# Attention and routed experts on one core: the maxima's transposition moved, one mask product for two blocks, the router's operands exchanged

## The edit

M and MM go to a later place in their group, in all lists. In the body of a batch, C goes from after Q0 and S8 to ahead of S7, and so ahead of Q0. In S0 to S5 the two blocks on the diagonal get their mask by one matmul of 256 columns instead of two of 128; the second score matmul of such a unit is issued with start off. The router's weights, padded with zeros to 32 columns, become the stationary operand, and x1 transposed streams with 128 columns; the four row blocks go to four column groups. That gives logits by expert, which R0 has ScalarE copy out and R1 transposes back. The weights' DMA now waits for the constants.

```diff
 ORDER = [
-    "LX B0 S0 B1 B2 PV1 PV2 B3 S1 M MM V0 LR V1 S2 S3 S4 LD XS B4 "
-    "PV0 B5 B6 OT S5 S6 B7 S7 B8 Q0 QL0 QS0 S8 C XB B9 S9 K0 LW KL0 KS0",
-    "B0 S0 B1 B2 S1 YT0 PV1 PV2 M MM YT1 LD S2 B3 S3 B4 OT S4 B5 "
+    "LX B0 S0 B1 B2 PV1 PV2 B3 S1 V0 LR V1 S2 S3 S4 LD XS B4 M MM "
+    "PV0 B5 B6 OT S5 S6 B7 C S7 B8 Q0 QL0 QS0 S8 XB B9 S9 K0 LW KL0 KS0",
+    "B0 S0 B1 B2 S1 YT0 PV1 PV2 YT1 S2 B3 S3 B4 M MM LD OT S4 B5 "
     "B6 PV0 S5 B7 S6 B8 S7 B9 S8 S9 WO0 WO1 ST LW",
-    "B0 B1 PV1 PV2 M MM B2 RV S0 S1 B3 LD OT LN Q1 QL1 B4 S2 B5 QS1 K1 KL1 S3 S4 PV0 "
+    "B0 B1 PV1 PV2 B2 RV S0 S1 B3 LD OT LN Q1 QL1 B4 S2 M MM B5 QS1 K1 KL1 S3 S4 PV0 "
     "S5 KS1 B6 S6 LW B7 XN0 XN1 B8 S7 B9 S8 R0 S9 R1",
-    "B0 M B1 MM PV1 PV2 S0 B2 S1 B3 RK LD OT S2 S3 LW SC0 B4 B5 PV0 B6 B7 S4 S5 S6 S7 B8 SC1 B9 S8 SC2 S9 SC3",
+    "B0 B1 PV1 PV2 S0 B2 S1 B3 RK M MM LD OT S2 S3 LW SC0 B4 B5 PV0 B6 B7 S4 S5 S6 S7 B8 SC1 B9 S8 SC2 S9 SC3",
 ]
...
-    "S0 S1 B0 B1 M S2 B2 PV1 PV2 B3 MM V0 LR LD V1 S3 B4 OT PV0 S4 "
+    "S0 S1 B0 B1 S2 B2 PV1 PV2 B3 V0 LR LD V1 S3 M MM B4 OT PV0 S4 "
...
-    "B0 B1 M B2 S0 MM DW B3 S1 PV1 PV2 RV S2 S3 LN B4 S4 B5 PV0 OT "
+    "B0 B1 B2 S0 DW B3 S1 PV1 PV2 RV M MM S2 S3 LN B4 S4 B5 PV0 OT "
...
-    "B0 M B1 B2 MM DW PV1 PV2 B3 RK B4 OT B5 SC0 B6 SC1 B7 SC2 B8 PV0 LW B9 SC3",
+    "B0 B1 B2 M MM DW PV1 PV2 B3 RK B4 OT B5 SC0 B6 SC1 B7 SC2 B8 PV0 LW B9 SC3",
...
-            + items("S0 ... S9", -2) + items("S0 S1 M MM PL3 S2 S3 S4 S5 S6 S7 S8 S9", -1))
+            + items("S0 ... S9", -2) + items("S0 S1 S2 S3 M MM PL3 S4 S5 S6 S7 S8 S9", -1))
...
-        wr = sb("wr", [P, CC, NE])
+        wr = sb("wr", [P, CC, P // TT])
+        turned_route = sb("turned_route", [P, P])
...
-        causal = sb("causal", [P, P], BF16)
+        causal = sb("causal", [P, 2, P], BF16)
...
+            sp.wait_ge(const_done, 1)
+            sp.dma_start(wr[:, :, 0:NE], router_w.rearrange("(k p) n -> p k n", p=P)).then_inc(weights_in, 16)
...
-                        def scores(dst, h, qt):
+                        def scores(h, qt, at):
                             hh_ = g4 * GH + h
                             w = (qt + 1) * P
-                            nc.tensor.matmul(dst[:, 0:w], q_stack[0:KS, hh_, qt * P:w], k_stack[0:KS, hh_, 0:w],
-                                             start=True, stop=False)
-                            return nc.tensor.matmul(dst[:, qt * P:w], ident_b[:], causal[:], start=False, stop=True)
+                            nc.tensor.matmul(pa[:, s, at:at + w], q_stack[0:KS, hh_, qt * P:w], k_stack[0:KS, hh_, 0:w],
+                                             start=(at == 0), stop=False)
+                        def mask(dst, triangle):
+                            return nc.tensor.matmul(dst, ident_b[:], triangle, start=False, stop=True)
 
                         if u < 2:
                             for j in range(2):
-                                last = scores(pa[:, s, j * 2 * P:(j + 1) * 2 * P], 2 * u + j, 1)
+                                scores(2 * u + j, 1, j * 2 * P)
+                            last = mask(pa[:, s, :].rearrange("p (k n) -> p k n", k=2)[:, :, P:2 * P], causal[:])
                         elif u < 6:
-                            scores(pa[:, s, 0:3 * P], u - 2, 2)
-                            last = scores(pa[:, s, 3 * P:T], u - 2, 0)
+                            scores(u - 2, 2, 0)
+                            scores(u - 2, 0, 3 * P)
+                            last = mask(pa[:, s, 2 * P:T], causal[:, :, :].rearrange("p k n -> p (k n)"))
                         else:
-                            last = scores(pa[:, s, :], u - 6, 3)
+                            scores(u - 6, 3, 0)
+                            last = mask(pa[:, s, 3 * P:T], causal[:, 0, :])
...
                     elif name == "R":                 # TensorE
-                        (waits for both XN)
-                        for t in range(2):
+                        if u == 0:
+                            (waits for both XN)
                             for c in range(CC):
-                                tt = 2 * u + t
-                                last = nc.tensor.matmul(pa[:, s, t * NE:(t + 1) * NE], x1T[:, c, tt * P:(tt + 1) * P],
-                                                        wr[:, c, :], start=(c == 0), stop=(c == CC - 1))
+                                for t in range(TT):
+                                    last = nc.tensor.matmul(pa[t * P // TT:(t + 1) * P // TT, s, 0:P], wr[:, c, :],
+                                                            x1T[:, c, t * P:(t + 1) * P],
+                                                            start=(c == 0), stop=(c == CC - 1))
+                        else:
+                            wait_read(pe, unit["R", 0], b, per)
+                            last = nc.tensor.transpose(pa[:, s, 0:P], turned_route[:], ident[:])
...
                     elif name == "R":                 # ScalarE
                         act.wait_ge(unit_ready, ready)
-                        nc.scalar.activation(route[:, 2 * u:2 * u + 2, :].rearrange("p t e -> p (t e)"), pa[:, s, 0:2 * NE],
-                                             ACT.Exp, scale=-1.0).then_inc(unit_read[s], 1)
+                        if u == 0:
+                            last = nc.scalar.activation(turned_route[:], pa[:, s, 0:P], ACT.Copy)
+                        else:
+                            logits = pa[:, s, 0:P].rearrange("p (t e) -> p t e", t=TT)[:, :, 0:NE]
+                            last = nc.scalar.activation(route[:], logits, ACT.Exp, scale=-1.0)
+                        last.then_inc(unit_read[s], 1)
...
+            g_.memset(wr[:], 0.0)
```

More of the change, by code:

```diff
@@ L118 @@
 PROLOGUE = (items("W1 W0 XS W2 C Q0 QL0 DQ0 K0 KL0 W3 Q1 QL1 DQ1 K1 KL1 DK0 DK1 W4 V0 V1 QS1 KS1 PL2", -3)
-            + items("S0 S1 S2 S3 S4 S5 S6 S7 S8 S9", -2) + items("S0 S1 M MM PL3 S2 S3 S4 S5 S6 S7 S8 S9", -1))
+            + items("S0 S1 S2 S3 S4 S5 S6 S7 S8 S9", -2) + items("S0 S1 S2 S3 M MM PL3 S4 S5 S6 S7 S8 S9", -1))
 EPILOGUE = items("PV1 PV2 F00 OT LR DW XB F10 YT0 YT1 F01 WO0 WO1 ST F11 RV LN F21 F02 "
@@ L435, in _ @@
                 sp.dma_start(raw[k], projections[k][1].rearrange("(k p) n -> p k n", p=P)).then_inc(raw_in[k], 16)
-            sp.dma_start(wr[:], router_w.rearrange("(k p) n -> p k n", p=P)).then_inc(weights_in, 16)
+            sp.wait_ge(const_done, 1)
+            sp.dma_start(wr[:, :, 0:NE], router_w.rearrange("(k p) n -> p k n", p=P)).then_inc(weights_in, 16)
             sp.dma_start(bias[:], bo.rearrange("(o n) -> o n", o=1).to_broadcast([P, C])).then_inc(weights_in, 16)
@@ L749, in run @@
                     elif name == "R":
-                        wait_read(pe, unit["XN", 0], b, per)
-                        apart(pe)
-                        wait_read(pe, unit["XN", 1], b, per)
-                        for t in range(2):
+                        if u == 0:
+                            wait_read(pe, unit["XN", 0], b, per)
+                            apart(pe)
+                            wait_read(pe, unit["XN", 1], b, per)
                             for c in range(CC):
-                                tt = 2 * u + t
-                                last = nc.tensor.matmul(pa[:, s, t * NE:(t + 1) * NE], x1T[:, c, tt * P:(tt + 1) * P],
-                                                        wr[:, c, :], start=(c == 0), stop=(c == CC - 1))
+                                for t in range(TT):
[5 more added lines that the diff above has]
+                            last = nc.tensor.transpose(pa[:, s, 0:P], turned_route[:], ident[:])
                     elif name == "RK":
@@ L902, in run @@
                         act.wait_ge(unit_ready, ready)
-                        nc.scalar.activation(route[:, 2 * u:2 * u + 2, :].rearrange("p t e -> p (t e)"), pa[:, s, 0:2 * NE],
-                                             ACT.Exp, scale=-1.0)\
-                            .then_inc(unit_read[s], 1)
+                        if u == 0:
[4 more added lines that the diff above has]
+                        last.then_inc(unit_read[s], 1)
                     elif name == "F0":
@@ L1205, in _ @@
                                  base=0, channel_multiplier=1)
-            g_.affine_select(out=causal[:], in_=causal[:], pattern=[[-1, P]], compare_op=ALU.is_ge, fill=MASKED,
+            g_.affine_select(out=causal[:], in_=causal[:], pattern=[[0, 2], [-1, P]], compare_op=ALU.is_ge, fill=MASKED,
                              base=0, channel_multiplier=1)
```

## The program it belongs to

```python
def attention(x):                       # x: (4, 512, 256) f32, 16 heads of 16
    q = x @ Wq
    c_latent = x @ Wc                   # latent: 128 wide
    k = c_latent @ Wk
    v = c_latent @ Wv
    scores = einsum('bhqd,bhkd->bhqk', q, k) / sqrt(16)
    scores = where(causal, scores, finfo.min)
    y = softmax(scores) @ v             # heads joined again
    return y @ Wo + bo

def experts(x):                         # 2048 tokens, 8 experts of width 512
    route = sigmoid(x @ router_w)       # router_w: (256, 8)
    max_ind = argmax(route, axis=1)     # one expert for each token
    h = silu(x @ gate_w[e]) * (x @ up_w[e])
    return (h @ down_w[e]) * max_prob   # of the token's own expert e

x = layernorm(x + attention(x))
x = layernorm(x + experts(x))
```

## The kernel as it stood

| | |
|---|---|
| time, median of 3 | 411.54 us (411.13 to 416.93) |
| the profiled execution | 414.39 us, its span 412.6 us |
| TensorE busy | 360.5 us (87%), mean granted clock 0.946 |
| VectorE busy | 257.0 us (62%) |
| ScalarE busy | 170.7 us (41%) |
| GpSimd busy | 140.6 us (34%) |
| chain that ended last, by engine | TensorE 65%, VectorE 12%, issue 5%, DMA 5%, GpSimd 4%, ScalarE 4%, SyncE's queue 2% |

### Profiler output for the unedited kernel

The page is one execution under the profiler, slowest core; times in us unless marked ns, Lnnn a source line. Parts: engine busy times, 40 slices in busy tenths (PEclk is TensorE's granted clock), DMA queues, the critical chain, the costliest instruction groups (busy, mean ns, idle before and its releaser), DMA issues.

```text
span 412.6 us, 8400 instructions
## 1 busy us (share of the span) xinstructions
PE 360.5 (87%) x2290; PEld 218.6 (53%) x2291; DVE 257.0 (62%) x705; ACT 170.7 (41%) x329; POOL 140.6 (34%) x196
## 2 busy tenths in 40 slices
PE   1687897799898998999899967998899999999991
PEld 1554454356475565655365523774556566665651
DVE  5589684676998869986759670558533444343441
ACT  2212573466646676563564654252122221222220
POOL 2220530324533465250541262134512333233323
PEclk9978998999999999995899896999999999999998
DMA  5267157654656855567164348113211111111100
GB/s 158 76 224 212 50 160 211 196 181 131 202 143 209 257 167 178 154 192 212 59 179 136 124 153 274 33 27 132 88 53 33 42 45 37 42 47 39 35 2 0
DMA packets 37967, 50.47 MB, mean 122 GB/s; under 512 B 5424, under 2 KB 29107, under 8 KB 37939
## 3 DMA queue, kind: packets, MB, share of 16 engines
q1 hardware_dynamic: 34496, 44.68, 35.9%
q0 software_dynamic: 1872, 4.22, 2.9%
q10 hardware_dynamic: 1571, 1.23, 1.0%
HBM read 31.88 MB, written 17.33 MB: 119 GB/s over the span
## 4 chain that ended last, share of the span: by engine, by line
PE 65%; DVE 12%; issue 5%; DMA 5%; POOL 4%; ACT 4%; SPq 2%; POOLq 0%; DVEq 0%; ACTq 0%
PE pa L574 20%; PE pb L574 8%; PE pv L725 8%; PE pa L555 7%; PE pb L692 6%; PE pa L661 5%; PE pb L585 2%; DVE rest L1048 2%; DVE row_max L1078 2%; PE pa L663 2%; DMA x_in<-x_turned_dram 2%; SPq L447 2%; PE pa L732 1%; ACT probs L880 1%; POOL part L1238 1%
## 5 line engine op out<-in xcount | busy, mean ns | idle before, releaser
L880 ACT ACTIVATE probs<-pb 128x512 f32<-128x512 f32 x160 | 89.9, 596 | 47.8 <-PE pb L692 46.3
L1214 POOL TENSOR_SCALAR_AFFINE_SELECT probs<-probs 128x512 f32<-128x512 f32 x64 | 39.6, 636 | 97.1 <-ACT probs L880 97.0
L661 PE MATMUL pa<-down 96*128 96x256 bf16 (+3 forms) x256 | 67.9, 322 | 5.4 <-DMA down<-qk_stacks 2.9
L692 PE MATMUL pb<-down 99*128 99x512 bf16 (+3 forms) x256 | 60.4, 312 | 5.5 <-ACT probs L880 4.7
L663 PE MATMUL pa<-causal,ident_b 128*128 128x128 bf16 x256 | 51.1, 231 | 0.0
L725 PE MATMUL pv<-probs,vv 128*32 128x256 f32 (+3 forms) x512 | 45.9, 481 | 3.4 <-POOL probs L1214 3.4
L1228 POOL DMA_INDIRECT out_dram<-probs,zi x23 | 25.1, 1090 | 69.1 <-DVE probs L974 67.5
L574 PE MATMUL pa<-gate,probs 128*128 x92 | 45.4, 618 | 2.1 <-ACT probs L834 1.7
L949 DVE TENSOR_TENSOR probs<-pa,probs 128x512 f32<-128x512 f32 x23 | 15.9, 690 | 47.2 <-PE pa L574 42.1
L574 PE MATMUL pb<-down,probs 128*128 x184 | 43.8, 381 | 1.5 <-ACT probs L840 1.5
L1074 DVE TENSOR_REDUCE row_max<-pa 128x1 f32<-128x384 f32 x64 | 35.2, 550 | 14.2 <-PE pa L663 14.1
(11 more groups left out here) (148 smaller groups left out, 503.4 us busy)
## 6 DMA issues: line engine op xcount, KB each, us to landing
qk_stacks<-part SPq DMA_DIRECT2D x84, 128.0 KB, 2.1
down<-qk_stacks SPq DMA_DIRECT2D x28, 384.0 KB, 4.9
gate<-L_ffn_gate_w_dram SPq DMA_DIRECT2D x8, 512.0 KB, 3.9
up<-L_ffn_up_w_dram SPq DMA_DIRECT2D x8, 512.0 KB, 6.2
down<-L_ffn_down_w_dram SPq DMA_DIRECT2D x8, 512.0 KB, 5.0
xs<-expert_rows SPq DMA_DIRECT2D x23, 129.0 KB, 2.1
x_in<-x_turned_dram SPq DMA_DIRECT2D x4, 512.0 KB, 6.7
xr<-L_attn_x_dram SPq DMA_DIRECT2D x4, 512.0 KB, 3.7
```

The source lines that it names most:

```text
L661: nc.tensor.matmul(dst[:, 0:w], q_stack[0:KS, hh_, qt * P:w], k_stack[0:KS, hh_, 0:w], start=True, stop=False)
L692: return nc.tensor.matmul(pb[:, u % 2, col:col + w], k_stack[0:KM, hh_, kt * P:(kt + 1) * P], q_stack[0:KM, hh_, kt * P:T], start=True, st ...
L880: nc.scalar.activation(probs[:, u, :], pb[:, u % 2, :], ACT.Exp, scale=SCORE_SCALE)\
L1214: return g_.affine_select(out=view, in_=view, pattern=[[0, k] for k in blocks] + [[1, P]], compare_op=ALU.is_ge, fill=0.0, base=0, channel ...
```

## Expected

TensorE was taken to set the pace in the first 250 us, the tail untouched. 4.5 + 1 + 2.4 + 0.6 - 1.7 = 6.8 us, of which 5 were taken for VectorE's lag: 406.5 us, range 402 to 411.

## On the chip

Slower: a run takes 0.9% more time than it did.

| | before | after |
|---|---|---|
| time, median of 20 runs each | 412.60 us | 414.61 us |
| ratio after to before, 95% interval | | 1.009 (1.0048 to 1.0131) |
| the profiled execution, its span | 414.39, 412.6 us | 412.02, 410.3 us |
| TensorE busy in the profile | 360.5 us | 354.5 us |
| mean granted clock in the profile | 0.946 | 0.953 |

The forecast was 406.5 us; the kernel became slower, by 0.9% going by the ratio and by 0.5% going by the medians. Ratios in this text leave disturbed runs out, medians are of all runs, and the two can differ by half a per cent, so the direction of the result is firmer than its size. Single executions of one kernel differ by 1.5% and more, and the two profiled ones happen to stand the other way round than the medians. So the traces are read for waits and for distances between two events of the same execution.

The account below looks back on a forecast made before the run.

Parts of the forecast that it names:

- C ahead of Q takes 1 us of K's wait away and costs 1 us in the first body: K's wait for the latent, 2.8 us in three places: 1 us counted as gain; Q, spill and stacks about 1 us later.
- the later load of x: First body: M later in the prologue delays x's load by some 0.7 us, part of the 1.7 us lost.
- M's move gives 4.5 of 6.6 us, and what comes back comes as waits behind VectorE: TensorE's five waits for the maxima, 6.6 us: 4.5 gained, some returning as waits for a slot behind VectorE's reductions.
- The router saves 2.4 us in all: Router's eight matmuls, 1.84 us: become 0.55 plus 0.15 transposition and 0.5 stall; 0.6 us saved each of four times.
- the merged mask 0.6: Diagonal masks in the scores: columns stay the same, 96 fewer instructions bring perhaps 0.6 us.
- VectorE as the true limit of these stages, so that waits only move, named as the way to a slower kernel (414 us): Attention: waits only move, late first spill holds S, router's ScalarE round lies bare; about 414 us, no chance of its own.

## Looking back

### Why the prediction was wrong

The direction was wrong: about 5 us less were forecast, and the kernel took more (medians 414.61 and 412.60 us, 0.5%; ratio 1.009, 1.0048 to 1.0131).

**The main cause** is the latent C ahead of Q0, and through it the time at which GpSimd does its bias addition. C ahead costs 2.1% by the ratios: 0.988 of the time before with C back at its old place, 1.009 with C ahead of Q0 and all else equal. By the medians it is about 1.1% (410.66 against 413.21 us of before, 414.61 against 412.60). With C ahead in the first body alone the ratio was 0.994, so most of it arises in the second and third body. There Q0 is made one C later, and GpSimd starts the low part of Q0 7.1 us after the group's transposition of outputs, against 5.3 with C back. The bias addition (2.19 us), which stands behind that low part in its list, is late with it, and falls into VectorE's splitting of the maxima, where an operation on 128x16 values is held 2.18 us (1.45 with C back, 0.17 alone); and it holds back the mask of the probabilities, so that TensorE waits 1.05 us for P times V and then 0.58 us for VectorE. The stretch of the second body around it takes 28.1 us instead of 23.9, that of the third 25.7 instead of 23.9. With the bias addition alone moved ahead of C, and C still ahead of Q0, the stretches take 24.3 and 23.8 us and the ratio is 0.989. That shows the cause of the longer stretches.

The hold fits what the Trainium skill describes in "SBUF — State Buffer", section "SBUF: two separate sides": GpSimd and, for some of its operations, VectorE share a pair of ports under an exclusive lock that is kept for a whole instruction, and the loser blocks entirely. The trace agrees: the operation of VectorE ended 0.03 us after GpSimd's addition, at 110.01 and 109.98 us.

Part of the 4.2 us lost in the second body goes with the granted clock: it was 0.83 there from 106 to 126 us, and 1.00 in the same window with C back. In the third body, without such a fall, the loss was 1.8 us. In the kernel with the whole change but M and MM ahead of Q1 in the third group, the hold and the waits are the same, the clock was 1.00 in both stretches, and each took 25.9 us. So the hold costs about 2 us a body and the lower clock some 2 us more where it came; why it came is not shown. That kernel's ratio was 0.996, against 1.009 for the whole change with the same hold, so not all of the 2.1% is the hold; what makes up the rest is open.

The steps of the prediction, one by one:

- *C ahead of Q takes 1 us of K's wait away and costs 1 us in the first body.* This step failed. K's wait did vanish, 2.8 us before and none after; all three of its places lay in the bodies, none in the prologue, where the prediction had placed one. But the prediction priced the later Q only where the trace of before showed its spill on the chain of waits, in the first body, and not at what stands behind Q in GpSimd's list in every body. The first body's cost was of the right order, though the ratios do not separate it well: some 2.5 us (0.994 with C ahead there alone, 0.988 with C back), against 1.7 forecast for it and the later load of x together; Q0's spill started there at 51.1 us, and at 49.2 with C back. The other bodies lost about 6 us by the ratios, and 5.7 in the two stretches of the traces (the lower clock included), and were booked as a gain.
- *M's move gives 4.5 of 6.6 us, and what comes back comes as waits behind VectorE.* The size was wrong, and so was the place. The wait for the maxima vanished, but with mask and router in both kernels and C at its old place the move changed the ratio from 0.990 to 0.988, inside the intervals, and the profiled spans were 403.9 and 404.0 us. The wait went over to the stacks, 2.9 to 8.8 us. A likely reading is that TensorE, no longer stopped by the maxima, reaches the scores of the next body earlier than the spill and load of Q and K allow. One contribution was seen: MM, now just ahead of Q1's spill in SyncE's list, starts that spill 1.57 to 1.76 us after its data are ready. With M and MM ahead of Q1 this fell to 0.08 to 0.24 us, and the ratio from 1.009 to 0.996, but the wait for the stacks did not shrink (7.3 us); in the traces the gain lies where the granted clock was higher, and why that order gained is open.
- *The router saves 2.4 us in all, the merged mask 0.6.* The direction was right, the size is not shown: the two together gave a ratio of 0.990, some 4 us. The eight matmuls went from 1.84 to 0.65 us, with 0.55 forecast, and the transposition took 0.33 us, with 0.15 forecast; the wait for ScalarE's copy was 0.40 us and showed in two places of four. The two were not run apart. Over 77 us of the second and third body, where both traces have a granted clock of 1.00, the kernel with both gains 0.3 us on that of before. Its trace gains much more behind them, where the profiled execution of before had a low clock (0.85 from 165 to 212 us), and the runs' mean granted clock was 0.958 and 0.944. How much of the 1% is work saved and how much is clock stays open.
- *VectorE as the true limit of these stages, so that waits only move, named as the way to a slower kernel (414 us).* The time was near, the mechanism half right: waits did move, but the limits were GpSimd's queue and the path of the stacks, with VectorE held as a consequence.

With C back at its old place the kernel took 0.988 of the time before by the ratio, which is just the forecast (406.5 of 411.54 us). That would have been luck: M's move gave nothing, and the kernel with mask and router alone already had 0.990.

### What to carry to other kernels

When a list fixes the order of several engines, moving one item on TensorE moves what depends on it on every other engine; before pricing it, read in each engine's list what stands behind the late item, above all a long operation on GpSimd that something urgent follows. A wait that TensorE shows may hide a second limit that is almost as late: before counting 6.6 us of idle time as a gain, ask what would be waited for next, here the stacks. And when a change has several parts that gain and lose 1% each, only runs of the parts tell which are which.

### What was not expected of the hardware

A VectorE operation on 128x16 values, 0.17 us when alone, was held to 2.18 us by one GpSimd addition over 128x1024 values, to 1.45 and 1.58 us in the kernel before; VectorE's reductions and subtractions that read PSUM ran beside such an addition in their usual 0.68 us. Eight f32 matmuls of 128 columns into four groups of 32 columns took 0.65 us together on TensorE, less than the eight of 8 columns with 128 columns of weights that they replace (1.84 us). Issuing the six DMAs of Q0's spill kept SyncE's queue busy for 3.84 us in the first body, some 0.6 us each, and for 4.4 us in the later ones.
